# Audio tower on one core: the first microseconds in another order (padding corner cleared in place of the frame buffer, identity first, first frames on two queues, expert weights later)

## The diff under test

Only the work ahead of and around the first two groups is reordered. GpSimd no longer clears `xin`: VectorE clears the last 128 columns of rows 64 to 95, where the padding frames lie. GpSimd makes the identity first, with a semaphore of its own that TensorE waits for in place of the one for all constants; an unused mask is no longer made. Group 0's frames for pairs 1 and 3 are issued by ScalarE's queue, those for pairs 0 and 2 by SyncE's. Group 1's frames are issued ahead of the weights of experts 0 and 1.

```diff
--- before.py
+++ after.py
@@ -67,7 +67,6 @@
         eps_cols = sb("eps_cols", [P, GP])
         ones_sq = sb("ones_sq", [P, P])
         head_mask = sb("head_mask", [P, HEADS])
-        parity_mask = sb("parity_mask", [PN, 2, HD])
         W_raw = sb("W_raw", [P, D * PATCH])
         bias_cols = sb("bias_cols", [P, 2])
         wqkv_sb = sb("wqkv_sb", [P, 3 * D])
@@ -160,6 +159,7 @@
         y_st = cflat[:, 0:TOK].rearrange("p (t d) -> p t d", d=D)
 
         s_const = sem("s_const")
+        s_ident = sem("s_ident")
         s_bias = sem("s_bias")
         s_small = sem("s_small")
         s_wraw = sem("s_wraw")
@@ -223,24 +223,25 @@
         EX2 = E // 2 - 1
 
 
+        SPLIT = 32
+
+        def frames(queue, g, p):
+
+            pair = g * GP + p
+            rows = x[bass.ds(2 * pair, 2), 0:N * STRIDE, :].rearrange("b (m r) d -> m b (r d)", r=STRIDE)
+            queue.dma_start(xin[0:2 * SPLIT, p, :], rows[0:SPLIT, :, :]).then_inc(s_xin[p], 16)
+            queue.dma_start(xin[2 * SPLIT:PN, p, :], rows[SPLIT:N, :, :]).then_inc(s_xin[p], 16)
+            rest = x[bass.ds(2 * pair, 2), N * STRIDE:T, :].rearrange("b r d -> b (r d)")
+            queue.dma_start(xin[PN:PM, p, 0:(T - N * STRIDE) * D], rest).then_inc(s_xin[p], 16)
+
         @block.sync
         def _(sp):
             nc_ = sp
             nc_.dma_start(W_raw[:, :], tok_W).then_inc(s_wraw, 16)
             sp.wait_ge(s_xzero, 1)
 
-            SPLIT = 32
-
-            def frames(g, p):
-                pair = g * GP + p
-                rows = x[bass.ds(2 * pair, 2), 0:N * STRIDE, :].rearrange("b (m r) d -> m b (r d)", r=STRIDE)
-                sp.dma_start(xin[0:2 * SPLIT, p, :], rows[0:SPLIT, :, :]).then_inc(s_xin[p], 16)
-                sp.dma_start(xin[2 * SPLIT:PN, p, :], rows[SPLIT:N, :, :]).then_inc(s_xin[p], 16)
-                rest = x[bass.ds(2 * pair, 2), N * STRIDE:T, :].rearrange("b r d -> b (r d)")
-                sp.dma_start(xin[PN:PM, p, 0:(T - N * STRIDE) * D], rest).then_inc(s_xin[p], 16)
-
-            for p in range(GP):
-                frames(0, p)
+            for p in range(0, GP, 2):
+                frames(sp, 0, p)
             small = [(bias_cols[:, 0:1], tok_b.rearrange("(p a) -> p a", a=1)),
                      (bias_cols[:, 1:2], b_out.rearrange("(p a) -> p a", a=1)),
                      (wqkv_sb[:, :], w_qkv), (wout_sb[:, :], w_out), (rw_sb[:, :], router_w),
@@ -253,12 +254,15 @@
                 sp.dma_start(w_raw[:, slot, H:2 * H].rearrange("p (j d) -> p j d", j=2),
                              w2[bass.ds(e, 1), :, :].rearrange("a (j p) d -> p (a j) d", j=2)).then_inc(w_loaded[slot], 16)
 
+            for p in range(GP):
+                sp.wait_ge(s_xt, 2 * p + 2)
+                frames(sp, 1, p)
             for e in range(2):
                 weights(e, e)
-            with sp.Fori(1, GROUPS) as g:
+            with sp.Fori(2, GROUPS) as g:
                 for p in range(GP):
                     sp.wait_ge(s_xt, (g - 1) * XT_STEPS + 2 * p + 2)
-                    frames(g, p)
+                    frames(sp, g, p)
 
             def combine(e, slot):
                 sp.dma_start(cbuf[:, slot, :], comb_dram[bass.ds(e, 1), :].to_broadcast([P, TOK])).then_inc(c_loaded[slot], 16)
@@ -288,32 +292,26 @@
 
         @block.gpsimd
         def _(pool):
-            pool.memset(gflat[:, 0:GP * STRIDE * D], 0.0).then_inc(s_xzero, 1)
+            pool.memset(ident[:, :], 0.0).then_inc(s_ident, 1)
+            pool.wait_ge(s_ident, 1)
+            pool.affine_select(out=ident[:, :], in_=ident[:, :], compare_op=ALU.not_equal, fill=1.0, base=0,
+                               pattern=[[-1, P]], channel_multiplier=1).then_inc(s_ident, 1)
             pool.memset(pool_tick[:, :], 0.0).then_inc(s_tick, 1)
-            pool.memset(ident[:, :], 0.0).then_inc(s_const, 1)
             pool.memset(ones_mean[:, :], 1.0 / D).then_inc(s_const, 1)
             pool.memset(ones_row[:, :], 1.0).then_inc(s_const, 1)
             pool.memset(eps_cols[:, :], EPS).then_inc(s_const, 1)
             pool.memset(minus_half[:, :], -0.5).then_inc(s_const, 1)
             pool.memset(ones_sq[:, :], 1.0).then_inc(s_const, 1)
             pool.memset(head_mask[:, :], 1.0).then_inc(s_const, 1)
-            pool.memset(parity_mask[:, :, :], 1.0).then_inc(s_const, 1)
             pool.memset(zeros2[:, :], 0.0).then_inc(s_const, 1)
-            pool.wait_ge(s_const, 9)
-            pool.affine_select(out=ident[:, :], in_=ident[:, :], compare_op=ALU.not_equal, fill=1.0, base=0,
-                               pattern=[[-1, P]], channel_multiplier=1).then_inc(s_const, 1)
-
+            pool.wait_ge(s_const, 7)
             pool.affine_select(out=head_mask[:, :], in_=head_mask[:, :], compare_op=ALU.is_ge, fill=0.0, base=0,
                                pattern=[[-HD, HEADS]], channel_multiplier=1).then_inc(s_const, 1)
 
-            pool.affine_select(out=parity_mask[:, 0, :], in_=parity_mask[:, 0, :], compare_op=ALU.is_ge, fill=0.0,
-                               base=N - 1, pattern=[[0, HD]], channel_multiplier=-1).then_inc(s_const, 1)
-            pool.affine_select(out=parity_mask[:, 1, :], in_=parity_mask[:, 1, :], compare_op=ALU.is_ge, fill=0.0,
-                               base=-N, pattern=[[0, HD]], channel_multiplier=1).then_inc(s_const, 1)
-            pool.wait_ge(s_const, 13)
+            pool.wait_ge(s_const, 8)
             pool.affine_select(out=head_mask[:, :], in_=head_mask[:, :], compare_op=ALU.is_ge, fill=0.0, base=HD - 1,
                                pattern=[[HD, HEADS]], channel_multiplier=-1).then_inc(s_const, 1)
-            pool.wait_ge(s_const, 14)
+            pool.wait_ge(s_const, 9)
 
             def invert(n, a, dg):
 
@@ -356,7 +354,7 @@
             def mask(i):
 
                 if i == 0:
-                    pool.wait_ge(s_const, 15)
+                    pool.wait_ge(s_const, 10)
                 pool.wait_ge(at_s["k"], i + 1)
                 pool.tensor_tensor(k_blk[:, i % 2, :, :, :],
                                    k_st[:, i % 2, :, :].rearrange("p a (u n) -> p a u n", u=1).to_broadcast([P, 4, 4, N]),
@@ -414,7 +412,7 @@
 
         @block.tensor
         def _(pe):
-            pe.wait_ge(s_const, 14)
+            pe.wait_ge(s_ident, 2)
             pe.wait_ge(s_wraw, 16)
 
             Wv = W_raw[:, :].rearrange("e (d f) -> e f d", f=PATCH)
@@ -695,6 +693,9 @@
 
         @block.scalar
         def _(act):
+            act.wait_ge(s_xzero, 1)
+            for p in range(1, GP, 2):
+                frames(act, 0, p)
             for c in range(4):
                 act.wait_ge(s_wt, c + 1)
                 act.activation(WT_hi[:, 4 * c:4 * c + 4, :], ps[:, 4 + c, :].rearrange("p (f e) -> p f e", f=4),
@@ -876,6 +877,7 @@
 
         @block.vector
         def _(dve):
+            dve.memset(xin[64:96, :, (T - N * STRIDE) * D:], 0.0).then_inc(s_xzero, 1)
             for c in range(4):
                 dve.wait_ge(s_wt_hi, c + 1)
                 dve.tensor_tensor(WT_lo[:, 4 * c:4 * c + 4, :], ps[:, 4 + c, :].rearrange("p (f e) -> p f e", f=4),
@@ -908,7 +910,8 @@
 
             for k in range(XT_STEPS):
                 frames_lo(0, k, 0)
-            dve.wait_ge(s_const, 14)
+            dve.wait_ge(s_ident, 2)
+            dve.wait_ge(s_const, 9)
             dve.tensor_tensor(centring[:, :], ident[:, :], ones_mean[:, :], ALU.subtract).then_inc(s_centring, 1)
             tokens(0, 0, first=True)
             with dve.Fori(0, GROUPS // 2 - 1) as j:
```

## The program it belongs to

```python
# x (64, 375, 128) padded to 376 frames; idx[n, p] = 8 * n + p, n < 46, p < 16
patches = x[:, idx, :]
h = einsum('bnpd,edp->bne', patches, W.reshape(E, Dx, P)) + b
h = h + attention(layernorm(h))          # 8 heads of 16
# experts, on layernorm(h), t = 64 * 46 = 2944 tokens
probs = softmax(x @ router_w + router_b)
top_w, top_idx = top_k(probs, 42); top_w = softmax(top_w)   # -> comb (tokens, 64)
u = gelu(einsum('td,edh->teh', xt, w1) + b1)     # H = 256
y = einsum('teh,ehd->ted', u, w2) + b2
h = h + einsum('ted,te->td', y, comb)
```

## Baseline

| | before |
|---|---|
| median of 3 runs | 1339.23 us (1337.95 to 1341.86) |
| the profiled execution: its time, its span | 1336.86 us, 1335.0 us |
| busy: TensorE, VectorE, ScalarE, GpSimd | 95%, 82%, 71%, 25% of the span |
| chain that ended last, by engine | TensorE 89%, VectorE 4%, ScalarE 2%, SyncE's queue 1% |
| TensorE's granted clock, mean of the span | 0.973 |

### Profiler output for the unedited kernel

How to read it: one execution, slowest core, us unless ns; L and a number is a source line. 1 busy time by engine, 2 the same in 40 slices (tenths; PEclk the granted TensorE clock), 3 DMA queues, 4 the chain that set the end, 5 groups by cost and what they waited for, 6 DMA issues and landing times.

```text
span 1335.0 us, 21897 instructions
## 1 busy us (share of the span) xinstructions
PE 1274.1 (95%) x6828; PEld 1050.2 (79%) x6828; DVE 1100.1 (82%) x1349; ACT 949.4 (71%) x1437; POOL 331.6 (25%) x297
## 2 busy tenths in 40 slices
PE   5998788769999999999999999999999999999998
PEld 5997566547888888888888888888888888888886
DVE  3332477657999999999999999999999999999997
ACT  3443355537878888787878788878787887888786
POOL 3111455421222222222222222222222222222220
PEclk7999899859999999999999999999999999999999
DMA  5440000032333333333233333332333233333321
GB/s 170 121 117 22 1 1 2 1 86 93 117 120 124 113 106 106 106 106 106 106 106 117 118 124 118 106 106 106 106 106 106 106 112 121 123 118 109 106 99 46
DMA packets 44848, 129.67 MB, mean 97 GB/s; under 512 B 4818, under 2 KB 32786, under 8 KB 36754
## 3 DMA queue, kind: packets, MB, share of 16 engines
q1 hardware_dynamic: 44818, 129.26, 29.2%
HBM read 126.98 MB, written 2.26 MB: 97 GB/s over the span
## 4 chain that ended last, share of the span: by engine, by line
PE 89%; DVE 4%; ACT 2%; POOL 1%; issue 1%; SPq 1%; DMA 0%; ACTq 0%; DVEq 0%; POOLq 0%
PE ps L644 13%; PE ps L634 13%; PE ps L646 13%; PE ps L635 13%; PE ps L633 13%; PE ps L645 13%; PE ps L445 2%; PE ps L435 2%; PE ps L446 1%; PE ps L447 1%; PE ps L469 1%; PE ps L512 1%; PE ps L462 1%; PE ps L528 1%; ACT cbuf L758 1%
## 5 line engine op out<-in xcount | busy, mean ns | idle before, releaser
L826 ACT ACTIVATE gbuf<-ps,b_col 128x512 f32<-128x512 f32 (+1 forms) x768 | 511.3, 666 | 200.6 <-PE ps L635 200.4
L1047 DVE TENSOR_TENSOR gbuf<-gbuf,cbuf 128x1024 f32<-128x1024 f32 (+1 forms) x384 | 511.6, 1332 | 73.1 <-ACT gbuf L826 62.5
L1054 DVE TENSOR_TENSOR parts_lo<-gbuf,parts_hi 128x1024 fp32r<-128x1024 f32 (+1 forms) x384 | 475.3, 1238 | 6.2 <-ACT parts_hi L835 6.2
L835 ACT ACTIVATE parts_hi<-gbuf 128x1024 fp32r<-128x1024 f32 (+1 forms) x384 | 390.1, 1016 | 4.0 <-DVE gbuf L1047 4.0
L644 PE MATMUL ps<-parts_lo,w_hi 128*128 128x512 f32 (+1 forms) x768 | 299.5, 390 | 0.7 <-DVE parts_lo L1054 0.7
L634 PE MATMUL ps<-x_hi,w_lo 128*128 128x512 f32 (+1 forms) x768 | 295.0, 384 | 0.0
L635 PE MATMUL ps<-x_hi,w_hi 128*128 128x512 f32 (+1 forms) x768 | 294.5, 383 | 0.0
L633 PE MATMUL ps<-x_lo,w_hi 128*128 128x512 f32 (+1 forms) x768 | 293.7, 382 | 0.2
L646 PE MATMUL ps<-parts_hi,w_hi 128*128 128x512 f32 (+1 forms) x768 | 293.6, 382 | 0.0
L645 PE MATMUL ps<-parts_hi,w_lo 128*128 128x512 f32 (+1 forms) x768 | 292.8, 381 | 0.0
L342 POOL TENSOR_TENSOR pool_tick<-eps_cols 128x1 f32<-128x1 f32 x62 | 11.9, 193 | 767.5 <-PE ps L646 767.5
(11 more groups left out here) (124 smaller groups left out, 842.2 us busy)
## 6 DMA issues: line engine op xcount, KB each, us to landing
cbuf<-comb_scratch SPq DMA_DIRECT2D x62, 1472.0 KB, 6.3
w_raw<-in_L_ffn_w SPq DMA_DIRECT2D x128, 128.0 KB, 5.9
gbuf<-in_x SPq DMA_DIRECT2D x32, 256.0 KB
gbuf<-in_x SPq DMA_DIRECT2D x32, 112.0 KB
cbuf<-comb_scratch SPq DMA_DIRECT2D x4, 512.0 KB, 4.6
out_y<-cbuf SPq DMA_DIRECT2D x5, 256.0 KB, 2.8
W_raw<-in_L_tok_W SPq DMA_DIRECT2D x1, 1024.0 KB, 4.9
cbuf<-comb_scratch SPq DMA_DIRECT2D x2, 448.0 KB, 4.2
```

What stands on the lines that cost most here:

```text
L826: act.activation(gbuf[:, gs, s:s + m], ps[:, 6 + t % 2, 0:m], ACT.Gelu, bias=b1_col[:, b, :]).then_inc(gelu_done, 1)
L835: act.activation(g_hi[:, gs, s:s + n], gbuf[:, gs, s:s + n], ACT.Copy).then_inc(hi_done, 1)
L1047: dve.tensor_tensor(gbuf[:, gs, s:s + n], gbuf[:, gs, s:s + n], cbuf[:, cs, s:s + n], ALU.mult).then_inc(mul_done, 1)
L1054: dve.tensor_tensor(g_lo[:, gs, s:s + n], gbuf[:, gs, s:s + n], g_hi[:, gs, s:s + n].bitcast(F32), ALU.subtract).then_inc(lo_done, 1)
```

## Forecast, written ahead of the run

The prediction took waits, not TensorE, to bound the kernel where the change acts. Group 1's transposes starting at 15.7 instead of 23.09 us win 7.4: 1339.2 - 7.4 = 1331.8 us, range 1328.8 to 1335.2.

## On the chip

The edit hardly moved the run time (-0.39%).

The changed kernel takes 1333.07 us (median of 9 runs, 1332.21 to 1337.63) beside 1338.33 us of the kernel before on the same chip: 0.9961 of it, 95% interval 0.995 to 0.9973, or 5.2 us less. Run a second time it took 1333.89 us, 0.9966 (0.9954 to 0.9978). The first profiled execution took 1333.79 us, with a span of 1332.1 us; the second one's span is 1330.3 us.

What follows compares the result with a forecast made beforehand.

Steps and rivals of the forecast that it cites:

- TensorE waits for frames there, and what is won reaches the end: Ahead of group 1, TensorE stands 6.9 us until frames land; from there it is nearly always busy, so gains reach the end.
- The token weights, W_raw, land 1 us later beside frames, and TensorE starts at 6.7: At the start, frames may cost the 4.9 us W_raw transfer 1 us, so TensorE starts about 6.7, 0.3 later than before.
- Group 0's frames are issued by 5.5 us: At the start, with two queues from about 1.3 us, group 0 is issued by 5.5 instead of 12.5 us.
- VectorE's work on group 0 ends at 15.7 us: Ahead of group 1, x_lo ends near 11.5, then eight frame steps of about 0.48 us and centring end at 15.7.
- Group 1's first pair is there by 15 us: On the queue, group 1's first pair is issued from about 10.4 us, when its buffer is free, and there by 15.
- The weights ahead of group 2's frames cost nothing: Before group 2, weights moved ahead of its frames are probably free: frames land at about 27.2 us, wanted at 28.5.
- The half clock comes back at the same price: At group 1's new start, the half clock of 23.1 to 26.1 most likely returns, same price; otherwise 1.5 us more won.

## Review

### Why the prediction was right in direction and too large

The main cause of the measured outcome: group 1's frames land sooner, and the wait of 6.9 us in which TensorE stood ahead of group 1 shrinks to 1.5 or 1.6 us. In a second profile of the changed kernel (the first was taken of a slower landing, 19.1 us) the first transpose of group 1 starts at 17.9 us instead of 23.1, 5.2 us sooner; the ratios to the kernel before, 0.9961 and 0.9966, are 5.2 and 4.6 us. About half or somewhat more of it is the order on SyncE's queue: with nothing but the expert weights moved behind those frames, the kernel before went to 1335.56 us, 0.9978 of its time, 2.9 us less; with only that put back, the changed kernel went from 1333.1 or 1333.9 to 1335.9 us, 0.9984 of the kernel before. The other parts together (the small clear, the identity first, the second queue) are worth the remaining 2 us or so.

The forecast of 1331.8 us (7.4 us less than 1339.2, range 1328.8 to 1335.2) came closer than its working earned: the kernel before has a median of 1338.33 us over 9 runs, not the 1339.2 of the 3 runs used, and that hides 0.9 us of the miss. The gain was about 5 us and not 7.4.

Step by step:

- *TensorE waits for frames there, and what is won reaches the end.* Right in the main. The time from group 2's first transpose to the embedding's last matmul is 90.4 to 90.5 us before and after, and no later stage grows by more than 0.6 us. In the spans 4.7 us of 5.2 reach the end in one profile of the changed kernel and 2.9 of 4.0 in the other.
- *The token weights, W_raw, land 1 us later beside frames, and TensorE starts at 6.7.* The cost was half of that: they took 5.4 to 5.5 us instead of 4.9, and TensorE started at 6.35 to 6.49.
- *Group 0's frames are issued by 5.5 us.* Nearly (6.3), but it was read as if they were there soon after. This is the step that failed. The last two pairs landed at 13.8 and 14.0 us in one profile and at 14.7 and 15.1 in the other, about as late as the last pair in the kernel before (14.6). The DMA engines' share was 1.04 from 6 us on; from 6 to 16 us they moved 2.10 MB where the old order moved 1.76. The second queue didn't help: with all of group 0's frames on one queue the same two pairs landed one behind the other at 11.5 and 13.2, though the last was issued 3.4 us later.
- *VectorE's work on group 0 ends at 15.7 us.* It was sized as eight steps in a row of 0.48 us. In the second profile its second four steps waited for those frames and began at 15.1 instead of 13.4; and they took 2.43 us instead of 1.92, with TensorE, which had stood still for 2 us, going down to half clock (0.68 from 13 to 16 us in the mean). VectorE was done at 17.7, 2.0 us late (18.8 in the first profile). With all frames on one queue it was done at 15.55 us.
- *Group 1's first pair is there by 15 us.* Not so, and this alone would have held TensorE as long. Issued at 11.2 to 11.6, the pair landed at 17.65 and at 18.85 in the two profiles. A landing of 2.4 us after the issue, read where the share was 0.5 to 0.75, does not hold where it is 1; there TensorE could start only up to 5.6 us after the issues' end. Both limits ended within 0.1 us of each other, and group 1 began at 17.9 and 19.1: 2.2 and 3.4 us later than forecast. Of the 7.4 us, 5.2 and 4.0 are left there. That the median gain is 5.2 us as well is partly chance.
- *The weights ahead of group 2's frames cost nothing.* Right: the pass of group 0's matmuls took 12.75 us in the second execution, 12.86 before.
- *The half clock comes back at the same price.* 3.0 us of it in one execution, as before (3.2), and 4.5 in the other, whose pass took 13.4 us. So the price varies from one execution to the next. With the small tensors moved behind group 1's frames, those frames landed at 15.4 and group 1 began at 16.9 us, 0.95 to 2.15 us sooner, now held by VectorE alone; the granted clock was half for 4.5 us, and group 2 began at 30.7, where the changed kernel had 30.6 and 32.5. That kernel's 1333.06 us are no gain. Whether the clock took it back isn't shown.

That the bytes ahead set the landing of group 1's frames in the changed kernel, more than the moment of issue, is borne out by two changes to it, with one profile each. Without the small tensors ahead the frames were issued as before and landed at 15.4. With all of group 0 on one queue they were issued 1.7 to 2.1 us later and still landed at 17.2. With the expert weights ahead of them they landed at 19.7, but there the issue came 1.2 to 1.5 us later too.

The other parts of the change, one at a time: clearing the whole buffer again cost 0.6 to 1.4 us, which is not clear of the noise, and not the 2.9 by which it delays the issues. All of group 0's frames on one queue took 1333.25 us, no loss. The Trainium skill, *DMA: Bandwidth & Descriptors*, section "Queues, rings and completion order", says that SyncE's and ScalarE's queues are rings on the same 16 engines, which serve them in turn. By that rule a second queue shortens the issuing and adds no engine; the traces agree: from 6 to 10 us one queue moved 237 GB/s and two moved 222 to 224 in the changed kernel (245 with the whole buffer cleared first), and two pairs of frames that landed 1.75 us apart on one queue landed 0.2 to 0.4 us apart on two. The second queue also held ScalarE: it loaded its table at 6.3 us, when its frames were issued, instead of at 0.81, and the load ended at 7.6, just when the first block of W_raw's transposes was there. With the buffer cleared first it came to 9.13, and the first block waited until 10.42.

What stays open: which share the identity's earlier place and the dropped mask have; they were not tried by themselves, and TensorE, which waited for W_raw until 6.35 to 6.49 us, started no sooner for them than before (6.41). Nor is it settled how the clear and the second queue share the 2 us or so that they bring together. Why frames land up to 1 us and more later in one execution than in another isn't settled either. And the intervals of the single parts (about 1.2 us on either side) overlap, so their sum isn't a check.

### What to carry to other kernels

Ahead of a forecast that issues transfers sooner, look at the DMA share of the stretch into which they move. Where it was 0.5 to 0.75 in these runs TensorE took up a pair of frames 2.2 to 2.4 us after its issues. Where it was 1 that took up to 5.6 us, and a second queue gave no gain that could be told. There the gain was in the order: what is needed last, here 0.5 MB of expert weights, goes last. Look also at what the second queue puts side by side (here two pairs that were needed one after the other) and at what its engine has to do itself. And a pass that starts after a pause has a stretch at half clock whose length was 3.0 and 4.5 us in two executions of one kernel, with 0.7 us between the passes; gains of that size need more than one profile.

### What the runs showed of the hardware that was not expected

The DMA share and the bytes moved can part. From 10 to 13 us, when small tensors moved in both, the share was 1.05 at 194 GB/s with two queues and 0.75 at 187 GB/s with group 0's frames on one queue; in the kernel before, with frames alone for the most part, it was 0.74 at 203 GB/s. The share adds up the time of packets that overlap, so a share of 1 with two queues did not mean that more bytes came. With one queue the frames moved at 237 GB/s at a share of 1.01, from 6 to 10 us.

ScalarE's table load came behind the transfers that ScalarE issued: at 0.81 us without them, at 6.3 with group 0's half from 1.5 us on, at 9.13 with the same half from 4.36 us on.
